# A graph network in one launch: one-hot factors from a 0/1 array scaled on ScalarE, a deeper gather ring, skip products in a loop, and unused slots that read scattered rows

**Profile.** One profiled execution on the slowest core, in us unless ns is written; L12 is line 12 of the kernel. 1 busy time (PEld: TensorE's weight loads), 2 busy tenths in 40 slices (PEclk: granted clock), 3 DMA queues, 4 the chain that ended last, 5 costly groups with the idle time before them and its releaser, 6 DMA issues. The chain is left out here.

```text
span 8278.5 us, 150624 instructions
## 1 busy us (share of the span) xinstructions
PE 5482.9 (66%) x27495; PEld 4227.6 (51%) x27496; DVE 5497.3 (66%) x18192; ACT 1704.1 (21%) x7425; POOL 5676.0 (69%) x5788
## 2 busy tenths in 40 slices
PE   0399603444458898846666638888667777688876
PEld 0133202333334444425555537777666766577775
DVE  9999702222257777746666667777667777577776
ACT  0000000000021111112222213333323333233333
POOL 4888776777727777707777727777467777477774
PEclk9999855555568878778998857777778788577777
DMA  1000002222222222313333412222322222322223
GB/s 70 5 5 5 6 7 85 53 53 52 52 28 51 51 51 51 49 30 105 105 105 105 99 31 54 53 53 53 39 54 54 54 54 54 40 54 54 54 54 39
DMA packets 230761, 428.77 MB, mean 52 GB/s; under 512 B 99014, under 2 KB 136227, under 8 KB 229667
## 3 DMA queue, kind: packets, MB, share of 16 engines
q0 software_dynamic: 198080, 391.01, 22.1%
q1 hardware_dynamic: 32211, 31.52, 1.2%
q10 hardware_dynamic: 144, 3.41, 0.1%
HBM read 401.07 MB, written 24.49 MB: 51 GB/s over the span
## 5 line engine op out<-in xcount | busy, mean ns | idle before, releaser
L513 POOL DMA_INDIRECT gat_rows<-gat_table,gat_index x2496 | 2355.2, 944 | 1083.7 <-issue 692.1
L351 POOL DMA_INDIRECT edges_by_receiver<-record,index x781 | 921.9, 1180 | 314.7 <-issue 237.8
L513 POOL DMA_INDIRECT attention_rows<-attention_table,attention_index x832 | 786.3, 945 | 437.7 <-issue 248.1
L513 POOL DMA_INDIRECT equivariant_rows<-equivariant_table,equivariant_index x832 | 818.0, 983 | 357.3 <-issue 244.4
L575 PE MATMUL gin_sums<-gin_rows,gin_onehot 128*125 128x128 f32 x1664 | 427.9, 438 | 952.4 <-DMA gin_rows<-in_x,gin_index 610.4
L513 POOL DMA_INDIRECT gin_rows<-in_x,gin_index x832 | 785.0, 944 | 291.9 <-issue 222.1
L575 PE MATMUL gat_sums<-gat_rows,gat_weighted 128*125 128x129 f32 x4992 | 958.5, 354 | 22.6 <-DVE gat_weighted L1979 11.7
L1860 PE MATMUL gat_turned_bank<-ident,gat_other 128*125 128x128 f32 x2496 | 544.3, 352 | 636.5 <-DVE gat_other L1908 635.5
L575 PEld LDWEIGHTS gat_sums<-gat_rows,gat_weighted 128*125 128x125 f32 x4992 | 863.6, 258 | 91.4 <-DVE gat_weighted L1979 87.3
L575 PEld LDWEIGHTS gin_sums<-gin_rows,gin_onehot 128*125 128x125 f32 x1664 | 366.9, 326 | 1013.5 <-DMA gin_rows<-in_x,gin_index 670.7
L1876 PEld LDWEIGHTS gat_terms_bank<-node_terms,gat_turned 125*128 125x128 f32 x4992 | 763.6, 233 | 0.0
(11 more groups left out here) (363 smaller groups left out, 10272.4 us busy)
## 6 DMA issues: line engine op xcount, KB each, us to landing
gat_rows<-gat_table,gat_index POOLq DMA_INDIRECT x2496
gin_rows<-in_x,gin_index POOLq DMA_INDIRECT x832, 2.5
equivariant_rows<-equivariant_table,equivariant_index POOLq DMA_INDIRECT x832, 2.6
attention_rows<-attention_table,attention_index POOLq DMA_INDIRECT x832
edges_by_receiver<-record,index POOLq DMA_INDIRECT x782
records<-edges_by_receiver SPq DMA_DIRECT2D x1, 6656.0 KB, 18.5
gat_table<-h SPq DMA_DIRECT2D x6, 571.3 KB
edges_by_receiver<-records SPq DMA_DIRECT2D x1, 3328.0 KB, 17.9
```

Source lines behind the costliest of these rows:

```text
L351: pool.indirect_dma_start(out=table[:, :], out_offset=bass.IndirectOffsetOnAxis(ap=index[:, k % 2, c:c + 1], axis=0), in_=record[:, k % 2, ...
L513: pool.indirect_dma_start(out=rows[:, j, :], out_offset=None, in_=table, in_offset=bass.IndirectOffsetOnAxis(ap=index[:, j:j + 1], axis=0))\
```

**Timings so far.**

| what | before |
|---|---|
| median of 3 runs (lowest to highest) | 8277.05 us (8264.58 to 8278.82) |
| the profiled execution: its own time, its span | 8279.68 us, 8278.5 us |
| busy share of PE, DVE, ACT, POOL | 66%, 66%, 21%, 69% |
| mean granted TensorE clock | 0.758 |
| scatter instructions on POOL: first and last start | 82.0 us, 1241.9 us |
| one-hots of the second order: first and last start | 335.9 us, 955.8 us |
| VectorE's wait for the table read back, up to 1262.5 us | 286.9 us |
| GIN gathers, first and last start; last matmul of their sums | 1265.1 us, 2318.8 us; 2337.0 us |
| equivariant skip selection on VectorE, first and last start | 2410.1 us, 2452.8 us |
| equivariant gathers, first and last start; last product of their rows | 2453.7 us, 3524.0 us; 3540.4 us |
| attention gathers, first and last start; last message | 3707.4 us, 4748.0 us; 4767.2 us |
| GAT gathers of three layers, first and last start; last matmul of their sums | 4893.3 us, 8186.9 us; 8219.3 us |

**Computes.**

```python
x = _layernorm(x + _L0_gnn_ref(x, edge_index, ...))              # GIN: segment_sum(h[src], dst), two matmuls
x = _layernorm(x + _L1_gnn_ref(x, edge_attr_4, edge_attr_8, ...))  # equivariant messages, plus per node
    sk_s = jnp.einsum('nm,nmk->nk', s, W_sk_s[node_species]) * MUL ** (-0.5)      # the skip products,
    sk_v = jnp.einsum('nmi,nmk->nki', v, W_sk_v[node_species]) * MUL ** (-0.5)    # 4 species
x = _layernorm(x + _L2_gnn_ref(x, edge_index, ...))              # attention over edges, segment sums over src
x = _layernorm(x + _L3_gnn_ref(x, edge_index, batch0, edge_attr_3, ...))  # three GAT convolutions, segment softmax
```

**Patch.**

1. Order stage: the two slot one-hots come from one 0/1 array (`slot_is`, made on VectorE), which ScalarE multiplies by two per-partition values. The ramps against which the one-hots are compared lie in PSUM, and so does the 0/1 mask of the ranking (`work.match`, in the banks of `spread` ahead of its use). The ring of scatter records has 12 places instead of 2; ScalarE fills 28 of the 71 groups of 11 columns first and the rest between its one-hot work.
2. An unused slot in lane p (0 to 127) now holds sender 24p, so row 0, 24, ... 3048, and receiver 1562 + 12p, where every unused slot named one row before.
3. GIN: ring of 8 groups instead of 4; the five weight tiles are cleared on VectorE ahead of the loop instead of on ScalarE behind it.
4. Equivariant: skip products and their selection go into the loop on groups, one block in each of its 25 turns of 8 groups, with a PSUM bank of their own, and the credits of the other semaphores are given at the start.
5. Finer stores of the tables (7 instead of 3 in `gin_nodes`, 5 instead of 3 for each GAT table), and one wait less on ScalarE in the GAT stages.

```diff
         base = work.base[:, b:b + 1]
-        chain(dve.tensor_scalar(work.inside[:, here], work.block[:, here], float(b + 1), None, ALU.is_equal))
-        chain(dve.tensor_tensor_scan(work.count[:, here], work.ones[:, here], work.inside[:, here], base, ALU.mult,
+        chain(dve.tensor_scalar(work.match[:, here], work.block[:, here], float(b + 1), None, ALU.is_equal))
+        chain(dve.tensor_tensor_scan(work.count[:, here], work.ones[:, here], work.match[:, here], base, ALU.mult,
                                      ALU.add))
-        chain(dve.copy_predicated(out=work.position[:, here], mask=work.inside[:, here].bitcast(I32),
+        chain(dve.copy_predicated(out=work.position[:, here], mask=work.match[:, here].bitcast(I32),
                                   data=work.count[:, here]))
...
+        record = sbuf("record", [SLOTS, FILL_RING, FILL, RECORD])
+        index = sbuf("index", [SLOTS, FILL_RING, FILL], I32)
+        nowhere = sbuf("nowhere", [SLOTS, TILES])
+        ramp_half = sbuf("ramp_half", [128, TILES], F16)
         ramp_int = sbuf("ramp_int", [128, TILES], I32)
+        slot_is = sbuf("slot_is", [SLOTS, SPREAD_RING, SLOTS], F16)
         slot_hot = sbuf("slot_hot", [SLOTS, SPREAD_RING, 2, SLOTS], F16)
         tile_hot = sbuf("tile_hot", [SLOTS, SPREAD_RING, TILES], F16)
         spread = ph.psum("spread", [SLOTS, 2, 2, 512])
+        work.match = spread[:, :, :, :].rearrange("p v h t -> p (v h t)")[:, 0:COLUMNS]
+        ramp_bank = ph.psum("ramp_bank", [128, 512])
+        halves = ramp_bank[:, 0:TILES // 2].bitcast(F16)
+        tile_ramp, slot_ramp = halves[:, 0:TILES], halves[:, 0:SLOTS]
         block = ph.block()
...
+            act.activation(m.record[:, :, 0], m.lane[:, :].to_broadcast([SLOTS, TILES]), ACT.Identity,
+                           scale=float(NODES // SLOTS)).then_inc(cleared, 1)
+            act.wait_ge(cleared, 2)
...
-            for k in range(FILLS + 1):
-                s = k % 2
+            def fill(k):
+                s = k % FILL_RING
...
+            def value_slots(c, s, used):
+                act.wait_ge(slots_found, made(c))
+                act.wait_ge(spread_done, free(c, SPREAD_RING))
+                act.activation(slot_hot[:, s, 0, :], slot_is[:, s, :], ACT.Identity, scale=receivers.key[:, ds(c, 1)])
+                act.activation(slot_hot[:, s, 1, :], slot_is[:, s, :], ACT.Identity, scale=senders.place[:, ds(c, 1)])\
+                    .then_inc(slots_valued, 1)
+
+            act.sem_inc(slots_valued, CREDIT)
+            for k in range(FIRST_FILLS):
+                fill(k)
+            filled_up = FIRST_FILLS
+            for low in range(0, SPREAD_TURNS, TURNS_OF_FILL):
+                in_turns(act, low, min(low + TURNS_OF_FILL, SPREAD_TURNS), value_slots, SPREAD_RING)
+                if filled_up <= FILLS:
+                    fill(filled_up)
+                    filled_up += 1
+            for c in range(SPREAD_TURNS * SPREAD_RING, COLUMNS):
+                value_slots(c, c % SPREAD_RING, c // SPREAD_RING)
+            for k in range(filled_up, FILLS + 1):
+                fill(k)
...
+            chain(dve.tensor_copy(ramp_half[:, :], ramp_int[:, :]))
+            chain(dve.tensor_copy(ramp_bank[:, 0:TILES // 2], ramp_half[:, :].bitcast(F32)))
 
             dve.sem_inc(one_hots_made, CREDIT)
+            dve.sem_inc(slots_found, CREDIT)
 
             def make_one_hots(c, s, used):
+                dve.wait_ge(slots_valued, free(c, SPREAD_RING))
+                dve.nop(nofuse=True)
+                dve.tensor_scalar(slot_is[:, s, :], slot_ramp, slot[:, ds(c, 1)], None, ALU.is_equal)\
+                    .then_inc(slots_found, 1)
                 dve.wait_ge(spread_done, free(c, SPREAD_RING))
                 dve.nop(nofuse=True)
-                dve.tensor_scalar(slot_hot[:, s, 0, :], slot_ramp[:, :], slot[:, ds(c, 1)],
-                                  receivers.key[:, ds(c, 1)], ALU.is_equal, ALU.mult)
-                dve.tensor_scalar(slot_hot[:, s, 1, :], slot_ramp[:, :], slot[:, ds(c, 1)],
-                                  senders.place[:, ds(c, 1)], ALU.is_equal, ALU.mult)
-                dve.tensor_scalar(tile_hot[:, s, :], tile_ramp[:, :], tile[:, ds(c, 1)], None, ALU.is_equal)\
+                dve.tensor_scalar(tile_hot[:, s, :], tile_ramp, tile[:, ds(c, 1)], None, ALU.is_equal)\
                     .then_inc(one_hots_made, 1)
 
             in_steps(dve, COLUMNS, [(0, make_one_hots)], SPREAD_RING)
             blocks_of_pairs(m, dve, chain, senders, work)
             dve.wait_ge(spread_done, made(COLUMNS - 1))
-            chain(dve.tensor_scalar(m.receiver[:, :].rearrange("p (h t) -> p h t", h=2), spread[:, 0, :, 0:half], MIDDLE,
-                                    None, ALU.add))
             chain(dve.tensor_copy(m.sender_place[:, :].rearrange("p (h t) -> p h t", h=2), spread[:, 1, :, 0:half]))
+            chain(dve.scalar_tensor_tensor(nowhere[:, :], m.sender_place[:, :], 0.0,
+                                           m.lane[:, :].to_broadcast([SLOTS, TILES]), ALU.is_equal, ALU.mult))
+            chain(dve.tensor_scalar(nowhere[:, :], nowhere[:, :], float(NODES // 2 // SLOTS), MIDDLE, ALU.mult, ALU.add))
+            chain(dve.tensor_tensor(m.receiver[:, :].rearrange("p (h t) -> p h t", h=2), spread[:, 0, :, 0:half],
+                                    nowhere[:, :].rearrange("p (h t) -> p h t", h=2), ALU.add))
...
-        index = ph.sbuf("index", [SLOTS, RING, GROUP], I32)
-        rows = ph.sbuf("rows", [SLOTS, RING, GROUP, D])
-        onehot = ph.sbuf("onehot", [SLOTS, RING, GROUP, LANES])
+        index = ph.sbuf("index", [SLOTS, DEEP, GROUP], I32)
+        rows = ph.sbuf("rows", [SLOTS, DEEP, GROUP, D])
+        onehot = ph.sbuf("onehot", [SLOTS, DEEP, GROUP, LANES])
...
-            in_steps(act, GROUPS, [(0, index_stage(act, m, index, m.sender, gathered, index_ready))])
-            for tile in (m.up[:, :], m.skip_w[:, :, :].rearrange("p z k -> p (z k)"),
-                         m.down[:, :, :].rearrange("p c k -> p (c k)"), m.radial1[:, :], m.radial2[:, :]):
-                lanes, n = tile.shape
-                act.copy(tile, m.earlier[0:lanes, 0:1].to_broadcast([lanes, n])).then_inc(zeroed, 1)
+            in_steps(act, GROUPS, [(0, index_stage(act, m, index, m.sender, gathered, index_ready))], DEEP)
...
         @block.vector
         def _(dve):
+            for tile in (m.up[:, :], m.skip_w[:, :, :], m.down[:, :, :], m.radial1[:, :], m.radial2[:, :]):
+                dve.memset(tile, 0.0).then_inc(zeroed, 1)
...
-            for quads in (range(0, 3), range(3, 5), range(5, 7)):
-                blocks = blocks_of(quads)
-                sp.wait_ge(up_ready, quads[-1] + 1)
+            for g in range(len(QUADS)):
+                blocks = blocks_of([g])
+                sp.wait_ge(up_ready, g + 1)
                 sp.dma_start(table[blocks.start * LANES:blocks.stop * LANES, :].rearrange("(b p) f -> p b f", p=LANES),
                              up[:, blocks, :]).then_inc(stored, 16)
-            sp.wait_ge(stored, 48)
+            sp.wait_ge(stored, 16 * len(QUADS))
 
...
-        skip_bank = sums[0:LANES, :, :, :].rearrange("p s q f -> p s (q f)")
+        skip_bank = ph.psum("skip_bank", [128, 512])
...
+            def copy_block(k, s, used):
+                if isinstance(k, int) or s != 0:
+                    return
+                act.wait_ge(skip_summed, used * 2 + (CREDIT - 2))
+                act.nop(nofuse=True)
+                act.copy(block_feat[:, :], m.feat[:, ds(used * LANES - LANES, LANES)]).then_inc(block_ready, 1)
...
-            for b in range(BLOCKS):
-                for half in range(2):
-                    if b >= 1:
-                        pe.wait_ge(skip_taken, 4 * b - 2 + 2 * half)
-                    pe.matmul(skip_bank[:, half, 0:2 * SKIP], m.feat[:, b * LANES:(b + 1) * LANES],
-                              m.skip_w[:, 2 * half:2 * half + 2, :].rearrange("p z k -> p (z k)"), start=True,
-                              stop=True).then_inc(skip_summed, 1)
+            pe.sem_inc(skip_summed, CREDIT)
+
+            def multiply_skip(k, s, used):
+                if isinstance(k, int) or s % 4:
+                    return
+                half = s // 4
+                pe.wait_ge(skip_taken, used * 4 + (2 * half + CREDIT - 4))
+                pe.nop(nofuse=True)
+                pe.wait_ge(block_ready, used + CREDIT)
+                pe.nop(nofuse=True)
+                pe.matmul(skip_bank[0:LANES, 0:2 * SKIP], block_feat[:, :],
+                          m.skip_w[:, 2 * half:2 * half + 2, :].rearrange("p z k -> p (z k)"), start=True,
+                          stop=True).then_inc(skip_summed, 1)
...
+            for s in (onehot_ready, products, product_ready, dot_begun, dot_ready, messages_ready, first_added):
+                dve.sem_inc(s, CREDIT)
...
+            for s in (added, skip_taken):
+                dve.sem_inc(s, CREDIT)
+
```

(76 more changed lines are left out.)

30 lines of the change are left out of this document (9 added, 21 removed).

**Outcome.** The kernel now needs 3.8% less time.

The kernel after takes 7957.23 us (median of 4 runs, 7954.08 to 7966.76) against 8274.52 us before (median of 4 too, 8264.58 to 8278.82): ratio 0.962, 95% interval 0.9603 to 0.9637. The profiled execution took 7956.15 us, its span is 7954.9 us, 323.6 us shorter than that of before. The mean granted clock is 0.765 (before 0.758).

What follows compares the result with a forecast made beforehand. The prediction took GpSimd, issuing indirect DMAs, to bound the kernel where the change acts. Savings of 160 + 45 + 43 + 50 + 10 = 308 us gave 7970 us, range 7900 to 8130.

Steps and rivals of the forecast that it cites:

- The largest term: Order stage: 782 scatters at 1.27 us each end near 1080 us instead of 1243 us, about 160 us saved.
- the one for the skip products: Equivariant stage start: GpSimd's last 43 us of waiting behind the skip products, before its credit came, disappears.
- GIN's ring: GIN stage: the deeper ring takes away most of 45.6 us of GpSimd's waits for sums, counted as 45 us.
- the unused slots: Ends of six edge stages: scattered rows instead of one row save 8 us each, 50 us in all.
- the cause given for the largest term: Order stage: VectorE's fast reads of on-chip memory slow GpSimd's scatters; ramps and mask in PSUM give 1.27 us throughout.
- The figure drawn from it: Order stage: one scatter every 1.27 us throughout, instead of 1.57 us beside VectorE's one-hots.
- The one-hots stay hidden: Order stage: one-hots keep a pitch near 0.8 us a column and end near 980 us, before the scatters.
- The case for a slower kernel: Order stage: wide ramp read at one element a cycle, 1.2 us a column, 8320 us; slower by over 0.2%: chance 0.05.
- "Nothing" for the products inside the loop: Equivariant loop: skip products cost VectorE about 1.5 us in 41 us, three quarters busy, so no time is lost.
- Finer stores: Table stores: storing in smaller pieces saves about 10 us in all.

**Why the prediction was right, and where its reasons were not.**

The time was forecast at 7970 us and is 7957 us; the savings were added up to 308 us and came to 323.6 us. The largest term and the one for the skip products held. That the total came so close is also luck: GIN's ring gave some 31 us less than forecast and the unused slots some 25 us more, and these two errors nearly cancel. And the cause given for the largest term was told too simply.

**The main cause.** Half of the gain, 161.0 us, lies ahead of the first GIN gather (1265.1 to 1104.1 us), and it comes from GpSimd being busy for 975 ns instead of 1180 ns in the mean with each of 781 scatters (761.7 instead of 921.9 us), which issue one behind another up to the end of the stage. The prediction said 160 us, and that holds. Its reason was that VectorE's fast reads of SBUF slow GpSimd and that ramps and mask in PSUM end this. The runs split that in two:

- For the ranking of the edges it is the place of the mask, and not by fast reads. With only the mask back in SBUF (measured once), 155 instead of 181 scatters started between 100 and 340 us, and the last one 34.5 us later. A scatter took 1.99 us beside the scan and the masked copy, which read the mask and a second array from SBUF, 0.96 us beside the same two with the mask in PSUM, and 0.96 us beside a fast compare that reads and writes SBUF.
- For the one-hots the place was sufficient and not necessary. With three one-hots on VectorE, but ramps and mask in PSUM and a ring of 2 records, scatters took 958 ns (1277 ns before) beside a VectorE without a free microsecond. With the ramps put back in SBUF in the changed kernel they took 969 ns and the kernel 0.9618 of the time before, against 0.962: in that kernel ScalarE makes the two products, and VectorE waits for it (idle for 76.2 us of 500). Filling those gaps with one more wide one-hot brought scatters to 1066 ns and cost 65 us, so the gaps count; but it is not the 1277 ns of before. What makes up the rest stays open: the one-hots that compare and multiply in one instruction, which that run does not have, are the rival not tried.
- The split is what turns the faster scatters into time. Without it VectorE needs 1.06 us a column from PSUM, the one-hots end at 1186 us, behind the last scatter, and the kernel gains 61 us (8285.52 to 8224.94 us).

So the step that was wrong is "I take VectorE's fast reads of on-chip memory as what slows GpSimd". The figure drawn from it, 1.27 us a scatter, held: 1.28 us in the mean with the gap (999.9 us for 781). In the trace of before, beside long instructions that take two arrays from SBUF, a scatter took longer than beside any fast one-array read. The scan is one; the count of edges by block is the other. Timeline of before (start us, length us):

```profile
213.00 1.71 POOL L351 DMA_INDIRECT edges_by_receiver<-record,index  x1 [0.30 <-issue]
...
214.94 0.97 DVE L267 SCALAR_TENSOR_TENSOR inside<-edge_block,edge_ones 128x782 f32<-128x782 f32 x1
215.02 1.72 POOL L351 DMA_INDIRECT edges_by_receiver<-record,index  x1 [0.31 <-issue]
```

A scatter takes 1.71 to 1.73 us there. The kernel after has the same 1.73 us in its count of the senders' blocks, so that this stretch is not mended. Length counts too: beside two-array instructions of 416 elements a scatter took 1.07 us, and in the equivariant stage, where VectorE multiplies arrays of 384 elements, a gather is busy for 971 ns in the mean.

The Trainium skill, page SBUF — State Buffer, section Who interferes with whom, names both cases: VectorE in a mode that uses two ports, and VectorE with two SBUF inputs against GpSimd reading SBUF. Both use a port pair that VectorE shares with GpSimd; in the two-port modes, it says, the pair goes to one engine for a whole instruction and the other is fully blocked. The traces agree with the direction: 1.99 and 1.73 us beside two arrays from SBUF, 1.28 us beside the one-hots from SBUF, and 0.96 us where VectorE reads PSUM. They show less than a full block for the fast case: a scatter of 0.96 us and a fast compare of 0.58 us ran at the same time, neither longer than usual. By its rule that whoever issues first holds up the other, VectorE may be the loser; in the run with the ramps in SBUF its wide one-hot is recorded at 492 instead of 437 ns, which points that way, but recorded lengths there are not firm (last section).

**The one-hots stay hidden: right.** Forecast was a pitch near 0.8 us with the wide one-hot some 200 ns longer; it is 0.755 us with 206 ns more, and one-hots end at 946 us. The case for a slower kernel, the wide one-hot from PSUM so slow that a column takes 1.2 us, did not come about. Its sum was also wrong: at 1.2 us a column, 782 columns from 336 us end near 1275 us and not near 1330 us. The Trainium skill, page VectorE: DVE Perf Modes, section The perf-mode tier table, gives a 16-bit scalar operation four elements a cycle from SBUF and at most two with PSUM; an estimate by that page's 0.96 GHz is 217 ns more for 832 elements, and the trace has 206 ns.

**GIN's deeper ring: mis-sized, 45 us forecast, 13.9 us measured.** The 45.6 us of waits for sums did leave (0.3 us after). But they came in 96 pieces, and each piece hid a gap of about 0.3 us that GpSimd has between two indirect DMAs anyway. The row of those gaps grew from 222.1 us in 729 to 253.0 us in 830. So 45.6 - 30.9 = 14.7 us were to be had. The ring was not tried alone; that it gave the 13.9 us is read from these rows.

**Skip products: 43 us forecast at the start of the stage.** The gap ahead of the equivariant gathers shrank from 116.7 to 67.4 us, by 49.3 us. With only the credits given first it was 72.8 us (2336.0 to 2408.8 us), so 43.9 us are the skip products, as forecast, and the other 5.4 us came ahead of the stage, where the stores are finer. Giving the credits first without moving the products is worth only 24.6 us, as GpSimd then waits for 25.9 us at one point, with the ring of 8 groups full. "Nothing" for the products inside the loop holds: the loop did not grow, it took 1060.1 us instead of 1070.3 us. GpSimd was busy for 808.1 instead of 818.0 us with the same 832 gathers in it, which is nearly all of the difference; why the gathers were shorter is not shown.

**Unused slots: mis-sized, 8 us a stage forecast, 11 to 14 us measured.** The forecast was 50 us for six stages. With one row again in all unused slots the changed kernel took 70 us longer, and the ends of its six stages 74.8 us. The forecast counted on about half of the 16 to 19 us between the last gather's start and the last sum of a stage; outside GAT 3 to 7 us of them remain.

**Finer stores: 10 us forecast, not tried alone.** Where they act (5.4 us ahead of the equivariant stage, 2.4 us ahead of GAT, and 10.5 us left between GAT layers once the unused slots are taken off) 18.3 us went. The wait taken from ScalarE acts on the GAT part as well, so how much is the stores' is not known.

**Not foreseen: 4.9 us given back** between the equivariant and the attention stage, with a lower granted clock. Windows of that stretch, one before and two after; columns as above, the clock third from the end:

```profile
3602.00:3660.00 58.00, 22.13 (x52) 8.72 (x52) 33.82 (x61) 4.54 (x18) 0.00 (x0) 0.66 0.02 7
...
3286.50:3339.00 52.50, 29.44 (x150) 20.82 (x150) 22.52 (x57) 12.01 (x27) 0.00 (x0) 0.87 0.00 0
3339.00:3400.00 61.00, 26.99 (x46) 10.62 (x46) 31.29 (x52) 3.92 (x15) 0.00 (x0) 0.50 0.02 7
```

From 3339 to 3400 us the clock is 0.50, which is the lower of TensorE's two levels, where the like stretch before had 0.66. The matmul of 384 columns took 753 ns in the mean instead of 597 ns, and TensorE's busy time in the whole gap between the stages rose by 6.5 us (62.1 to 68.6 us). With one row again in all unused slots the clock stood at 0.50 and 0.54 in most of the gap, which took 11 us more still. No run changed the clock alone, so it is the likely cause and not a shown one. I don't know what sets the moment at which it falls.

**What to carry to other kernels.**

Where GpSimd issues indirect DMAs on the path, look at the busy time of a single one in each stretch and at what VectorE does beside it. Here a long instruction that takes two arrays from SBUF cost it most (1.99 us beside the scan, 1.73 us beside the count, against 0.96 us), a stream of one-hots from SBUF without gaps came next (1.28 us), and beside the same work from PSUM it stayed at 0.96 us. Putting one operand in PSUM was enough here; so was a kernel in which VectorE has gaps and less to multiply (0.97 us). Test each alone before paying for both. A wait can be taken off at most by what it exceeds the gap that is there without it, and padded slots that all name one row are cheap only until the last groups of a stage are padding.

**What the runs showed of the hardware that I had not expected.**

- Scatters fall into step with VectorE: about one in two columns of 0.793 us before, two in three columns of 0.913 us with the extra one-hot, with lengths of 0.95 and 1.18 us in turn.
- Recorded lengths on VectorE need the pitch beside them. In the run with only the credits moved, whose order stage is that of before, the wide one-hot is recorded at 559 ns in the median instead of 439 ns, and VectorE starts 949 instructions in 250 us, as before (948).
- 128 reads of one row in HBM are slower than of 128 rows: groups of four such gathers were summed 6.4 us apart, groups with scattered rows 5.0 us apart, the pace at which GpSimd issues them.
